# Low parts of the weight matrices in three instructions each, and two splits of the last layer at other places

## The edit

Each low part of a weight matrix is written by three POOL instructions of 384 columns instead of one of 1152, and all counts of `w_lo_done` are multiplied by NC = 3. On ACT and POOL the split of matrix 6 stands ahead of the rows of context 2 (it stood between pieces of the "mr" keys on ACT). The split of matrix 7 moves from the s = 3 round to behind it: on POOL behind the low parts of the values of s = 3, just ahead of the split of matrix 8; on ACT behind `exp_of(3, 3)`, ahead of `weight_hi_of(3, 2)`.

```diff
@@ -298,7 +298,7 @@
             def load_w(n):
                 if n >= 3:
 
-                    sp.wait_ge(w_lo_done, 1 if n == 3 else n)
+                    sp.wait_ge(w_lo_done, NC * (1 if n == 3 else n))
                 sp.dma_start(stage_of(n), w_in[n // 3, n % 3].rearrange("(c p) o -> p c o", p=P)
                              ).then_inc(w_loaded[n if n < 3 else 0], 16)
 
@@ -326,7 +326,7 @@
             sp.dma_start(lnab[:, :, :], lnab_in).then_inc(vec_loaded[0], 16)
             load_w(3)
 
-            sp.wait_ge(w_lo_done, 2)
+            sp.wait_ge(w_lo_done, NC * 2)
             sp.wait_ge(ring_full, job("t", 1, NC - 1))
             load_adj(1)
             load_w(4)
@@ -365,8 +365,9 @@
 
             def split_w(n):
                 pool.wait_ge(w_hi_done, n + 1)
-                pool.tensor_tensor(w_lo[:, n % 3, :, :], stage_of(n), w_hi[:, n % 3, :, :].bitcast(F32),
-                                   ALU.subtract).then_inc(w_lo_done, 1)
+                for k in range(NC):
+                    pool.tensor_tensor(w_lo[:, n % 3, k, :], stage_of(n)[:, k, :], w_hi[:, n % 3, k, :].bitcast(F32),
+                                       ALU.subtract).then_inc(w_lo_done, 1)
 
             def values_lo(s, name, hi, lo, ks=range(NB)):
                 for k in ks:
@@ -429,7 +430,6 @@
                     split_w(w_number(s + 1, 0))
                     for b in SHARED[2]:
                         scale_and_shift(2, b)
-                    split_w(w_number(s + 1, 1))
                 weights_of(s, 0)
                 weights_of(s, 1)
                 weights_lo(s, 0)
@@ -437,6 +437,7 @@
                 values_lo(s, "hl", hl_hi[x], hl_lo[x])
                 if s == 1:
                     split_w(w_number(s + 1, 2))
+            split_w(w_number(4, 1))
             split_w(w_number(4, 2))
             for b in SHARED[3]:
                 scale_and_shift(3, b)
@@ -515,7 +516,7 @@
 
                 if I == 0 and s == 4:
 
-                    act.wait_ge(w_lo_done, 9)
+                    act.wait_ge(w_lo_done, NC * 9)
                 elif I == 0:
 
                     act.wait_ge(score_full, count(4, NB - 1))
@@ -596,12 +597,10 @@
                 if s == 1:
                     split_w(w_number(s + 1, 0))
                 if s == 3:
+                    split_w(w_number(s + 1, 0))
                     context_rows(2)
-                    mixed_hi_of(s, "mr", range(1))
-                    split_w(w_number(s + 1, 0))
-                    mixed_hi_of(s, "mr", range(1, NC))
+                    mixed_hi_of(s, "mr")
                     shared_norms(2)
-                    split_w(w_number(s + 1, 1))
                     exp_of(s, 0)
                     pre_norm(4, xhat)
                     exp_of(s, 1)
@@ -728,7 +728,7 @@
                 pe.wait_ge(ht_lo_done, count(s, k, NC))
 
             def wait_weight(s, slot):
-                pe.wait_ge(w_lo_done, w_number(s, slot) + 1)
+                pe.wait_ge(w_lo_done, NC * (w_number(s, slot) + 1))
 
             def mix_keys(s, name, slot):
                 wait_weight(s, slot)
@@ -1261,7 +1261,7 @@
                     dve.wait_ge(*weight_split(s - 1, J))
                 elif J == 0:
 
-                    dve.wait_ge(w_lo_done, 3)
+                    dve.wait_ge(w_lo_done, NC * 3)
                 mark(dve.copy_predicated(right[:, lo:hi], low[:, :].bitcast(I32), left[:, lo:hi]))
                 if J > 0:
                     dve.scalar_tensor_tensor(t[:, 0:lo], left[:, 0:lo], ROOT_H, adjt[x][:, J, 0:lo], ALU.mult, ALU.mult)
```

## The program it belongs to

```python
# first part, per sublayer l (H = 384)
m_left, m_right = h @ W_left[l].T, h @ W_right[l].T
u = where(upper or diagonal, h @ m_left.T, h @ m_right.T) * adj / sqrt(H)
attention = exp(u) * adj / (row sum + 1e-10)
h = relu(layer_norm(attention @ (h @ W_lin[l].T + b_lin[l])))
# second part
p = softmax(h @ h.T / sqrt(H)); attn = p * adj / (row sum + 1e-10)
ctx = triu(attn, 1) @ h_left + diag(attn) * h_self + tril(attn, -1) @ h_right
out = x + relu(layer_norm(ctx))        # h_left, h_self, h_right: h @ W.T + b
```

## Where the time went without the edit

| | |
|---|---|
| median of 3 runs | 292.12 us |
| profiled execution, its own time | 292.27 us |
| its span on the slowest core | 290.7 us (cores 286.7 to 290.7) |
| PE busy | 259.3 us, 89% |
| DVE busy | 184.1 us, 63% |
| ACT busy | 111.0 us, 38% |
| POOL busy | 114.2 us, 39% |
| chain that ended last | PE 66%, DVE 16%, issue 9%, ACT 3%, DMA 3%, POOL 2% |

### One profiled run, no edit

One profiled execution on the slowest core, in us unless ns is written; L12 is line 12 of the kernel. 1 busy time (PEld: TensorE's weight loads), 2 busy tenths in 40 slices (PEclk: granted clock), 3 DMA queues, 4 the chain that ended last, 5 costly groups with the idle time before them and its releaser, 6 DMA issues.

```text
span 290.7 us, 4761 instructions; the slowest of 8 cores (286.7 to 290.7 us)
## 1 busy us (share of the span) xinstructions
PE 259.3 (89%) x1414; PEld 240.8 (83%) x1414; DVE 184.1 (63%) x511; ACT 111.0 (38%) x195; POOL 114.2 (39%) x97
## 2 busy tenths in 40 slices
PE   5679999999999999999998979999999779969900
PEld 5568999889998899998987969999989679959900
DVE  2823655244663425595388978479557985668996
ACT  0453153524474321655243067224457232233220
POOL 2170066533099200475035639303224603233651
PEclk9979999999999999999999979999999969999965
DMA  6994007044202000000002200000000000000022
GB/s 140 311 300 136 0 2 218 17 101 122 78 3 72 9 0 3 0 2 1 0 4 81 81 0 2 1 0 2 0 2 2 0 0 2 0 0 3 21 94 104
DMA packets 8521, 13.94 MB, mean 48 GB/s; under 512 B 688, under 2 KB 6960, under 8 KB 8496
## 3 DMA queue, kind: packets, MB, share of 16 engines
q1 hardware_dynamic: 8496, 13.64, 16.0%
HBM read 12.06 MB, written 1.57 MB: 47 GB/s over the span
## 4 chain that ended last, share of the span: by engine, by line
PE 66%; DVE 16%; issue 9%; ACT 3%; DMA 3%; POOL 2%; DVEq 1%; SPq 1%; ACTq 0%; POOLq 0%
PE ring L685 12%; PE ring L687 12%; PE ring L686 12%; PE score L686 5%; PE score L685 5%; PE score L687 5%; PE ring L743 3%; PE ring L744 3%; PE ring L747 3%; PE ring L845 3%; DMA w_stage<-in_w 3%; DVE td L1285 2%; DVE td L1289 2%; DVE xres L1092 1%; DVE unread L1286 1%
## 5 line engine op out<-in xcount | busy, mean ns | idle before, releaser
L387 POOL TENSOR_TENSOR td<-td,adjt 128x512 f32<-128x512 f32 x13 | 17.0, 1322 | 61.8 <-ACT td L507 61.8
L381 POOL TENSOR_TENSOR d_lo<-td,d_hi 128x512 fp32r<-128x512 f32 (+1 forms) x21 | 29.7, 1428 | 18.9 <-ACT d_hi L547 18.9
L685 PE MATMUL ring<-w_hi,ht_hi 128*128 128x384 f32 x108 | 36.4, 337 | 0.0
L687 PE MATMUL ring<-w_hi,ht_lo 128*128 128x384 f32 x108 | 36.4, 337 | 0.0
L686 PE MATMUL ring<-w_lo,ht_hi 128*128 128x384 f32 x108 | 36.3, 337 | 0.0
L1223 DVE TENSOR_TENSOR mix<-ring,mix 128x512 fp32r<-128x512 f32 x24 | 15.8, 687 | 31.5 <-ACT mix L483 31.5
L685 PE MATMUL ring<-hl_hi,d_hi 128*128 128x386 f32 x84 | 29.7, 354 | 3.7 <-POOL d_lo L381 2.6
L685 PE MATMUL score<-ht_hi,mix 128*128 128x256 f32 (+2 forms) x96 | 31.8, 331 | 1.3 <-DVE mix L1223 1.3
L368 POOL TENSOR_TENSOR w_lo<-w_stage,w_hi 128x1152 fp32r<-128x1152 f32 x7 | 19.2, 2743 | 32.3 <-ACT w_hi L469 32.3
L686 PE MATMUL score<-ht_lo,mix 128*128 128x256 f32 (+2 forms) x96 | 31.3, 326 | 0.0
L687 PE MATMUL score<-ht_hi,mix 128*128 128x256 f32 (+2 forms) x96 | 31.1, 324 | 0.0
(11 more groups left out here) (170 smaller groups left out, 623.7 us busy)
## 6 DMA issues: line engine op xcount, KB each, us to landing
w_stage<-in_w SPq DMA_DIRECT2D x7, 576.0 KB, 5.1
adjt<-in_adjt SPq DMA_DIRECT2D x2, 1024.0 KB, 8.5
xres<-in_x SPq DMA_DIRECT2D x8, 192.0 KB, 6.0
vec<-in_vec SPq DMA_DIRECT2D x1, 960.0 KB, 8.4
vec<-in_vec SPq DMA_DIRECT2D x1, 768.0 KB, 11.2
out<-xres SPq DMA_DIRECT2D x1, 768.0 KB, 3.8
out<-xres SPq DMA_DIRECT2D x4, 192.0 KB, 2.3
adjt<-in_w SPq DMA_DIRECT2D x1, 576.0 KB, 9.5
```

The lines of the kernel that those rows point to most:

```text
L381: pool.tensor_tensor(d_lo[:, J, 0:w], td[:, J, 0:w], d_hi[:, J, 0:w].bitcast(F32), ALU.subtract).then_inc(weight_lo, 1)
L387: pool.tensor_tensor(td[:, J, 0:S], td[:, J, 0:S], adjt[s % 2][:, J, :], ALU.mult).then_inc(weight_done, 1)
L685: pe.matmul(dst, a[0], b[0], start=start, stop=False)
L687: return pe.matmul(dst, a[1], b[0], start=False, stop=stop)
```

## On the chip

Change in run time: +2.5%.

The changed kernel takes 299.68 us (median, 299.21 us the fastest) against 292.31 us for the kernel before on the same chip: a ratio of 1.0248, 95% interval 1.0231 to 1.0264, so 2.5% or 7.3 us slower. (Of the runs, those in which a whole die ran at a lower clock are left out of the ratio.)

What follows compares the result with a forecast made beforehand. PE was taken to bound the kernel. To 292.1 us it added 6 us, for context 3 starting about 6.2 us later net of the gain, giving 298.0 us, 8 times in 10 between 295.2 and 300.6.

Steps and rivals of the forecast that it cites:

- The wait for the load: Ahead of context 3: matrix 8 lands near 185.6 us, PE idles some 9 us, context 3 starts about 6.2 us later, net.
- The gain ahead of it: Around the s = 4 transposes: PE waits of 1.9 and 1.3 us close, about 3.2 us; the clock may give 1 us.
- The clock behind the long wait: Behind PE's idle time before context 3: the granted clock falls again, roughly taking back the 1 us won.
- Three instructions in place of one: POOL's low parts of the weight matrices: writing each in three pieces should cost under 0.3 us in all.
- The outcome on the other side: Load of matrix 8 lands before ACT comes to it, only gains left: about 288 us; faster by over 0.2% given 0.05.

## Afterwards

### Why the forecast of slower was right, and which terms were off

The main cause of the 7.3 us: the split of matrix 7 (POOL's subtraction that makes its low part, and ACT's rounding ahead of it) now comes behind the values of the s = 3 sublayer on POOL, and since all later matrices go through one staging buffer, the load of matrix 8 starts only after it (181.6 us). ACT has its rounding of matrix 8 ahead of the first values of s = 4 and stood 8.8 us before the load; the PSUM banks of these values stayed full, and PE waited 9.3 us for context 3, the attention product of s = 3. With the load of matrix 8 left out and every instruction of PE, DVE, ACT and POOL in place, the kernel took 287.44 us instead of 299.68 us. With ACT's rounding of matrix 8 put behind the rows of context 3 and the load just as late, it took 289.50 us. With the split of matrix 7 alone put back at its place of before, it took 289.19 us. Both halves of the cause, the late load and ACT's fixed order, are shown.

The forecast was 298.0 us, against 299.68 us measured. The mechanism was right; its total came as close as it did because two errors of about 1 us stood against each other. Step by step:

- **The wait for the load.** Forecast: matrix 8 lands at 185.6 us, ACT's rounding of it ends at 186.8, PE is idle for some 9 us and starts context 3 6.2 us later than before. The order of events and the length of the wait were right: 185.5, 186.7 and 9.3 us on the slowest core (core 6). That the absolute times agree is in part luck, as this core came to context 2 at 140.0 us, 1.7 us later than the slowest core of before, which no term held. Counted from context 2, as means over the cores, PE started context 3 only 4.3 us later (48.2 against 43.9). The forecast's 6.2 leaves out the 1 us that it grants the clock ahead of context 3; with it, it is 5.2, and the start came 0.9 us sooner than that. The load took 3.9 us and not 5.1 (the median over all loads of a staging buffer; an early one, beside other transfers, took up to 10.8 us), the split took 3.3 us and not 2.7 (3.05 us as one instruction at the same place), and the gain ahead was 0.2 us larger.
- **The gain ahead of it.** Forecast: two DVE operations that had run into POOL's splits get short, so PE's waits of 1.9 and 1.3 us close, and the clock gives back about 1 us: 4.2 us. The collisions were read rightly, and the total agrees: from context 2 to context 3, the changed kernel with the load of matrix 8 left out takes 42.0 us against 46.3 before, 4.4 us less. Its parts differ a little. PE's first transpose of s = 4 came 3.6 us earlier. From there to the last matmul of the first values PE took 13.0 us before and 11.3 us in the changed kernel; with the three instructions alone, where the clock did not fall, it took 12.0 us, so about 1.0 us of this is likely the clock. And 0.8 us went back, most of it to a wait of 0.7 us that opened ahead of context 3. With matrix 7 alone put back, the stage from context 2 to the normalized rows was 27.0 us, against 25.7 in the changed kernel and 30.0 before, so 1.3 us of it hang on the place of matrix 7.
- **The clock behind the long wait: the term that was mis-sized.** Forecast: it "roughly takes back the 1 us won". Measured: the clock fell to 0.50 (1.2 GHz) during the idle time, and PE's first work behind it ran there. From PE's start on context 3 to the first row sum on DVE it took 4.3 us, and 2.5 us both before and without the load of matrix 8, on every core. The second row sum came another 0.2 us late as a mean (0.4 us on core 6, where the clock stayed low longer). That is 2.0 us, double what was put in. It is this error that hides the other one: 4.3 and 2.0 us were measured, where 5.2 and 1 were forecast, so both sums are near 6.2.
- **Three instructions in place of one.** Forecast: under 0.3 us in all. In the changed kernel that is not contradicted: with one instruction each and both moves kept, the ratio to before is 1.0209 against 1.0248, in intervals that overlap. But the forecast missed what they do by themselves: in the kernel before, three instructions alone made it 1.4 us faster (290.55 against 291.99 us), as a DVE operation caught behind a split waits for one piece, 0.9 us, and not for all of it, 2.5 us. The moves took that same collision away, so the two gains do not add.
- **What is left.** The mean start of context 2 is 1.0 us later in the changed kernel's execution (138.75 against 137.73 us). Up to there, the kernel without the load of matrix 8 and the one with ACT's rounding of it put later hold the same instructions, and they came to context 2 at 137.97 and 137.74 us. So most of this 1.0 us is a difference between executions and not an effect of the change. It is the largest part of the distance between 298.0 and 299.7; the rest is small (0.2 us in the time of the kernel before, 0.1 us behind context 3).

The outcome on the other side, that the load lands before ACT comes to it (about 288 us), is close to what the kernel without the load showed: 287.4 us. It was the order of the waits that decided between the two.

### What to carry to other kernels

When a piece of work is moved later, follow its semaphores to the transfers that they release and ask which engine meets the arrival first, and what stands behind it in that engine's fixed order: here moving one split of 2.7 us on POOL to a later place cost 10.5 us (299.68 against 289.19 us). A DVE operation that is far longer than its size beside a long POOL instruction can be helped by cutting that instruction into pieces (-1.4 us) or by moving it (a further 1.4 us with the split of matrix 6 early), and the two have to be priced together. A wait of PE can cost more than its length, as the work behind it may start at the low clock: it did behind waits of 9.3 and 1.9 us, and did not behind waits of 1.3 and 1.2 us. And count times from a common event when two executions are compared, or a late start hides the errors of the terms behind it.

### What the runs showed of the hardware

- A DVE operation on 4 columns took 2.53 us beside a POOL subtraction of 2.69 us, 0.86 us beside one of about 1 us, and 0.15 us alone: in these rows it waits for the end of the one POOL instruction in progress. An operation on 128 columns with one of its two inputs in PSUM took 0.27 us beside the same kind of POOL subtraction, and 0.28 us (at 133.28 us in after) with POOL idle.
- PE's 9.3 us of idle time brought the granted clock from full to 0.50 well before they were over (0.99 in the first 5 us of the stretch from 178 us, 0.50 in the next), and on the slowest core the clock stayed at 0.50 for 5 us of full work behind them. Before the change, a wait of 1.9 us was followed by a clock of 0.66 between 169 and 174 us. With the low parts in three instructions alone the wait at the same place was 1.2 us, and the clock was 1.00 in the 5 us behind it.
- The same 576 KB load took 3.9 us on the slowest core here with no other load beside it (3.8 to 4.8 us by core), and 7.6 to 10.8 us among the first loads of the kernel.
